# First attention of an audio tower: the row of sums copied out of PSUM by VectorE, the values by ScalarE

## The edit

The copy of the row of sums moves from ScalarE to a new stage of VectorE. VectorE waits for the product, copies the row and raises `sums_ready`; ScalarE waits for `sums_ready` and copies the 64 rows of output. The table of durations that `plan` reads says so too: each head's product is now followed by 0.5 on VectorE and 0.5 on ScalarE instead of 1.0 on ScalarE.

```diff
@@ attention0
-            pieces.append((before, (("PE", 1.86), ("ACT", 1.0))))
+            pieces.append((before, (("PE", 1.86), ("DVE", .5), ("ACT", .5))))
@@ ScalarE, heads
-                            row = D0 * (1 - odd)
-                            act.wait_ge(s["pv_psum"], z.at("pv_psum", i))
-                            if hd >= 4:
-                                act.wait_ge(s[f"sums_loaded{hd % 4}"], z.at(f"sums_loaded{hd % 4}", 16))
-                            fn(z.own_sums[row:row + 1, pair % 2, 0:T], bank[row:row + 1, z.b + 3, 0:T], ACT.Copy)\
-                                .then_inc(s["sums_ready"], 1)
+
+                            act.wait_ge(s["sums_ready"], z.at("sums_ready", i))
                             fn(z.U[half_of(odd), pair, 0:T], bank[half_of(odd), z.b + 3, 0:T], ACT.Copy)\
                                 .then_inc(s["u_ready"], 1)
@@ VectorE
+                def heads(z):
+                    s = z.s
+                    for hd in range(H0):
+                        pair, odd = divmod(hd, 2)
+                        row = D0 * (1 - odd)
+                        dve.wait_ge(s["pv_psum"], z.at("pv_psum", hd + 1))
+                        if hd >= 4:
+                            dve.wait_ge(s[f"sums_loaded{hd % 4}"], z.at(f"sums_loaded{hd % 4}", 16))
+                        v.tensor_copy(z.own_sums[row:row + 1, pair % 2, 0:T], bank[row:row + 1, z.b + 3, 0:T])\
+                            .then_inc(s["sums_ready"], 1)
+                        yield
...
-                stages = {"norm0": norm(0), "qkv": qkv, "maxima": maxima, "out0": out0, "norm1": norm(1), "route": route}
+                stages = {"norm0": norm(0), "qkv": qkv, "maxima": maxima, "heads": heads, "out0": out0, "norm1": norm(1), "route": route}
```

## What the kernel has to compute

```python
def _L0_attn_ref(x, Wq, Wk, Wv, Wo):
    scale = DIM_HEAD ** (-0.5)                 # 8 heads of 64
    q, k, v = (proj(Wq), proj(Wk), proj(Wv))
    dots = jnp.einsum('bhqd,bhkd->bhqk', q, k) * scale
    attn = jax.nn.softmax(dots, axis=-1)
    out = jnp.einsum('bhqk,bhkd->bhqd', attn, v)
    out = out.transpose(0, 2, 1, 3).reshape(b, n, INNER)
    return jnp.einsum('bne,ce->bnc', out, Wo) + x
```

## The kernel as it stood

| | |
|---|---|
| median of 3 runs | 2498.78 us (2485.57 to 2500.29) |
| the profiled execution, its span | 2492.4 us, 2490.6 us |
| TensorE busy | 2193.8 us (88%) |
| VectorE busy | 1588.4 us (64%) |
| ScalarE busy | 1105.3 us (44%) |
| GpSimd busy | 397.9 us (16%) |

### One profiled run, no edit

The page is one execution under the profiler, slowest core; times in us unless marked ns, Lnnn a source line. Parts: engine busy times, 40 slices in busy tenths (PEclk is TensorE's granted clock), DMA queues, the critical chain, the costliest instruction groups (busy, mean ns, idle before and its releaser), DMA issues. The chain is left out here.

```text
span 2490.6 us, 36389 instructions
## 1 busy us (share of the span) xinstructions
PE 2193.8 (88%) x13232; PEld 1364.1 (55%) x13232; DVE 1588.4 (64%) x3383; ACT 1105.3 (44%) x2321; POOL 397.9 (16%) x463
## 2 busy tenths in 40 slices
PE   5989898998898985997887888888888799999998
PEld 2545454554444543785555665566556466666665
DVE  6365556655555552455565656656665399999998
ACT  4555555554445552333243334333433255555554
POOL 0011111100001000002222122211120022222222
PEclk7998888888888887998798998999999699999999
DMA  4010000010000000111000000000000111111111
GB/s 142 7 26 17 23 23 23 23 53 20 20 20 22 18 16 20 53 56 49 10 11 16 19 27 23 17 13 11 10 16 11 54 39 62 62 62 62 62 62 37
DMA packets 62885, 82.10 MB, mean 33 GB/s; under 512 B 12454, under 2 KB 57046, under 8 KB 60278
## 3 DMA queue, kind: packets, MB, share of 16 engines
q1 hardware_dynamic: 54708, 63.40, 8.8%
q0 software_dynamic: 5168, 14.51, 1.8%
q10 hardware_dynamic: 2834, 1.88, 0.2%
HBM read 49.97 MB, written 13.83 MB: 26 GB/s over the span
## 5 line engine op out<-in xcount | busy, mean ns | idle before, releaser
L1895 ACT ACTIVATE s_arena<-bank,s_m_b 128x371 f32<-128x371 f32 x512 | 254.6, 570 | 240.5 <-PE bank L1851 238.4
L1921 DVE TENSOR_TENSOR s_arena<-s_arena 128x742 f16<-128x742 f32 x256 | 290.3, 1134 | 8.8
L792 PE MATMUL bank<-s_arena,s_V 128*128 128x371 f32 (+1 forms) x768 | 266.9, 483 | 13.7 <-ACT s_arena L918 13.6
L792 PEld LDWEIGHTS bank<-s_arena,s_V 128*128 128x128 f32 (+1 forms) x768 | 141.0, 192 | 98.3 <-issue 29.9
L994 DVE TENSOR_REDUCE s_Mx<-bank 128x2 f32<-128x742 f32 x192 | 172.0, 924 | 26.0 <-PE bank L760 24.0
L1849 PE MATMUL bank<-s_arena,s_up_hi 128*128 128x371 f16 x512 | 165.5, 323 | 6.2 <-DMA s_arena<-yT_lo_all 6.2
L1948 POOL TENSOR_TENSOR s_arena<-s_arena 128x371 f32<-128x371 f32 x112 | 116.1, 1037 | 321.7 <-DVE s_arena L1930 321.5
L1864 PE MATMUL bank<-s_arena,s_down 128*128 128x371 f16 x512 | 165.3, 323 | 1.2 <-DVE s_arena L1921 1.2
L1850 PE MATMUL bank<-s_arena,s_up_hi 128*128 128x371 f16 x512 | 165.6, 323 | 0.0
L1851 PE MATMUL bank<-s_arena,s_up_lo 128*128 128x371 f16 x512 | 165.5, 323 | 0.0
L1861 PE MATMUL bank<-s_arena,s_down 128*128 128x371 f16 x512 | 164.6, 321 | 0.3 <-DVE s_arena L1919 0.3
(11 more groups left out here) (298 smaller groups left out, 4687.2 us busy)
## 6 DMA issues: line engine op xcount, KB each, us to landing
s_arena<-gateT_all SPq DMA_DIRECT2D x16, 1484.0 KB, 6.6
s_arena<-s_arena SPq DMA_DIRECT2D x160, 96.0 KB, 2.1
s_down<-in_m_W POOLq DMA_DIRECT2D x3, 2048.0 KB, 8.0
s_arena<-sorted_x SPq DMA_DIRECT2D x54, 64.0 KB, 1.8
sorted_y<-s_arena SPq DMA_DIRECT2D x54, 64.0 KB, 1.5
s_rows_in<-in_x SPq DMA_DIRECT2D x14, 187.5 KB, 2.4
s_h0T<-s_arena SPq DMA_DIRECT2D x128, 1.5 KB
s_Wo<-in_m_W POOLq DMA_DIRECT2D x8, 256.0 KB, 3.1
```

What stands on the lines that cost most here:

```text
L792: n = mm(bank[:, z.b + 3, 0:T], z.V[0:ROWS[k], k, hd // 2, D0 * (hd % 2):D0 * (hd % 2) + 2 * D0], z.P[0:ROWS[k], hd % 2, k, :], start=k == ...
L1895: nc.scalar.activation(d.hid[:, c, :], hid_bank(n, c), ACT.Gelu_apprx_tanh, bias=res["m1_b1"][:, e, c:c + 1]).then_inc(s["gelu_done"], 1)
L1921: v.tensor_tensor(d.hid_lo[:, some, :], d.hid[:, some, :], d.hid_hi[:, some, :], ALU.subtract)\
```

## Timing with the edit

The kernel now needs 2.1% more time.

The changed kernel took 2552.93 us (median of 4 runs, 2548.08 to 2557.19), the kernel before 2499.53 us beside it: a ratio of 1.0214 (95% interval 1.0191 to 1.0237), 53 us slower.

A forecast was written before the change was run, and what follows sets the result against it. TensorE was taken to bound the heads stretches and VectorE the maxima. Some 3 us for later banks, 4 for busy VectorE and 3 for reordering were summed as +5 to +10 on 2499: 2505 us, between 2480 and 2535.

The forecast's parts named there:

- The copy itself: First-layer attention heads: chain not shortened, bank free about 0.1 us later per head; some 3 us, plus 4 for busy VectorE.
- The new order of the engines: First-layer attention: new durations in the plan reorder all engines, some us either way; counted as 3 us against.
- Few copies meet the maxima: First-layer attention, maxima stretches where VectorE is the limit: few of the moved copies fall there; no separate size.
- freed ScalarE time brings little: First-layer attention, heads stretches: ScalarE time freed by the move gains little, since TensorE was full; no separate size.
- The rival named: Heads and maxima: VectorE awaiting products delays other sequence's remainders and maxima, 0.3 us per head; 2570 us; over 1% slower: 0.20.

## Afterwards

### Why the prediction was wrong

It said 2505 us, within 2480 to 2535; the kernel took 2552.9. The cause is a turn that the change moved without touching it. Each engine runs the stages of a sequence in order. VectorE's new stage, the copies of the sums, therefore pushed the reciprocals of the first six heads' sums, VectorE's first turn of the next stage `out0`, behind the last head's product and copy. Before, they ran beside the last products. TensorE needs them for the spread, the matmuls that copy each row of reciprocals over its head's 64 rows; behind the spread come the scaling on VectorE and the projection with `Wo` on TensorE. TensorE waited 15.0 us for these reciprocals, and not once in the kernel before; and the plan, which knew of their new place, interleaved the two sequences otherwise. With those reciprocals put ahead of the last head's copy, in the plan and in VectorE's turns, and all copies left on VectorE, the kernel took 2499.8 us, a ratio of 0.9982 (0.9948 to 1.0016): nothing of the loss is left.

- **The copy itself: right.** The prediction held that the chain is not shortened and that the bank comes free 0.1 us later per head. VectorE's copy took 0.54 us against 0.47 on ScalarE. The hand-over to ScalarE was 0.04 us in the case 428.98 to 429.02 us, where 0.11 had been assumed. TensorE's waits for the values fell from 13.6 to 11.5 us over the phase. In the changed plan, moving the copies with the reciprocals kept early made no clear difference: 1.0094 (1.0067 to 1.0121) with them on VectorE, 1.0084 (1.0058 to 1.0110) with both on ScalarE. Elsewhere they are not free: with the copies inserted into the old order of the turns the kernel took 2520.2 us, a ratio of 1.0062 (1.0032 to 1.0093), with 14 us more idle time of TensorE.
- **The new order of the engines, counted at 3 us: the step that failed.** The prediction took the reordering as a matter of some us either way, and did not look at the place of `out0` behind `heads` on VectorE. What the order did has two parts. First, the reciprocals are late on the chip: with the changed plan kept and only these taken early, the kernel took 2518.5 us, 34 us less (in ratios 1.0214 and 1.0094, 1.2% or 30 us). TensorE's wait for them fell from 15.0 to 2.4 us, and its projections from 74.7 to 66.3 us busy (52.2 in the kernel before). Second, the plan, made for late reciprocals and for copies on VectorE, interleaves the two sequences otherwise: with that order alone and both copies on ScalarE the kernel took 2520.3 us (ratio 1.0084). TensorE was then idle less than before (98.9 us against 108.8) but busy 36 us more, at a mean granted clock of 0.83 instead of 0.86. In this run the matmuls of the scores rose from a mean of 328 to 346 ns, those of the projection from 289 to 352 ns, though TensorE never waited for a reciprocal there. Part of the busy time is spare matmuls, 112 of them where there had been 98 (42.2 us busy where it was 34.4). Why the clock is lower in that order was not isolated.
- **Few copies meet the maxima, and freed ScalarE time brings little: right.** In the stretch from 399 to 419 us, where VectorE works on maxima, it makes no copy of sums. ScalarE's 56 us less of work bought nothing: even the best of these variants, with the same 128 copies moved, is level with the kernel before.
- **The rival named (VectorE, standing for a head's product, holds back the other sequence, about 2570 us): right that VectorE's standing costs, wrong in whom it holds back.** Between 40 and 1000 us VectorE stood 201 us waiting for products, but TensorE's waits for the maxima fell from 41.2 to 36.7 us. Its waits for VectorE's query remainders (what the fp16 copy of a query leaves over) rose from 4.4 to 12.4 us, and they stay at 12.1 us with the reciprocals taken early. The work held back at the larger price was that of the same sequence: the reciprocals start at 455.56 us behind a copy at 455.10 that had waited 1.69 us for its product. By the Trainium skill (PSUM — Partial Sum Buffer, Engine vs sequencer instructions) VectorE's queue is strictly first in, first out. The trace agrees at this place: the reciprocals need nothing of the last two heads, and start only behind that copy.

How large the first part is depends on the order around it: late reciprocals cost 34 us in the changed plan and 75 us in the plan made for early ones (2574.5 against 2499.8 us; by the ratios 1.2% and 3.3%). Without any moved copy, a plan that puts them behind the last product cost 0.6% (2516.2 us), with 5.7 us of such waits. Single traces part the 54.7 us of the first phase into 25.9 for the order alone, 8.9 more with the copies on VectorE and the reciprocals early, and 19.9 more with the reciprocals late. They put this last part lower than the medians do, because the later phases, with unchanged instructions, took between 1495 and 1522 us in the traces of these kernels. The parts are sure in sign and rough in size.

### What to carry to other kernels

Where each engine runs a fixed order and each stage keeps its turns together, a new turn on an engine also fixes the place of every later turn there: list what now stands behind its wait, and above all what used to run early. Here the place of one 1.3 us instruction per sequence, in the plan and on the engine, decided the result: with it early in both, the kernel with all 60 us of copies moved was level with the one before. When a plan is made anew from a changed table, time the new order with the old work as well, since the order alone was worth 0.8%.

### What the runs showed of the hardware

In these runs waits of TensorE of one to two microseconds cost more than themselves. Two kernels with the same plan differ only in whether VectorE takes the first reciprocals before or behind the last head's copy. With them behind, TensorE waited for them 31.0 us in all; its first phase was idle 28.5 us more and busy 44.5 us more, at a mean granted clock of 0.82 instead of 0.85. Where TensorE stood idle 1.94 us before the spread, the mean granted clock in the 7.5 us around was 0.65, and 12 matmuls took 3.63 us instead of 2.15 at a clock of 1.00. In the changed kernel, after a wait of 1.21 us, the spread still had a clock of 1.00 and the projection behind it 0.56; in the same order with both copies on ScalarE and no wait, that projection had 1.00 and took 2.26 us instead of 3.85. Waits are not the only cause: in that kernel without such waits the mean clock of the phase was as low as in the changed one, 0.83.

A copy of one row out of PSUM was not cheaper than one of 64 rows: on ScalarE 1 by 371 elements took 0.47 us and 64 by 371 took 0.48. On VectorE the one row took 0.54 us, about as much as its 64 by 384 subtraction (0.56 us).
